# Adjacency chunks right of the diagonal are only summed in the first pass, and read again and transposed in the second part

## What was changed

In the first pass only the chunks with `c <= g // 2` (20 of 32) are transposed and stored; the other 12 are only summed. After the pass these 12 chunks are loaded from the adjacency matrix again by GpSimd, in three raw slots, their 24 units transposed by VectorE into six places (four of `tr`, two in the fourth slot of `araw`), multiplied from there and stored. The unit (g, g+1) of an even g lies in a kept chunk, and is multiplied in the first pass once `ys` of the group g+1 is there: 40 units in the first pass, 24 in the second part. The moments of the first normalisation move behind VectorE's third chunk, and ScalarE's first two row sums ahead of the normalisation. The two last row groups (7 and 6) are complete at the end of the first pass and need no addition.

```diff
+        in_araw = araw[:, SLOTS - 1]...            # two units in the fourth slot
+        units_t += [in_araw[:, i] for i in range(CHUNK_UNITS)]
+        PLACES_B = list(range(TSLOTS)) + [UT + i for i in range(CHUNK_UNITS)]
+        RAW_B = SLOTS - 1
...
-        units_a = [(g, j) for g in range(GROUPS) for j in range(GROUPS)]
+        def kept_chunk(g, c):
+            return c <= g // CHUNK_UNITS
+        part_b = [(g, c) for g in reversed(range(GROUPS)) for c in range(CHUNKS) if not kept_chunk(g, c)]
+        units_a = units_of([k for k in part_a if kept_chunk(*k)])
+        units_b = units_of(part_b)
...
             for n, (g, c) in enumerate(part_a):
                 if n >= SLOTS:
-                    gp.wait_ge(t_ready, CHUNK_UNITS * (n - SLOTS + 1))
-                    gp.wait_ge(part_dve, consumed[n - SLOTS][0])
-                    gp.wait_ge(part_act, consumed[n - SLOTS][1])
-                for quarter_pair in ((0, 2), (1, 3)):
...
+                    chunk_read(gp, n - SLOTS)
+                load_chunk(gp, g, c, c)
+            for m, (g, c) in enumerate(part_b):
+                if m < RAW_B:
+                    chunk_read(gp, len(part_a) - CHUNKS + m)
+                else:
+                    gp.wait_ge(t_ready, UNITS_A + CHUNK_UNITS * (m - RAW_B + 1))
+                load_chunk(gp, g, c, m % RAW_B)
...
-            for n in range(len(units_a)):
-                keep_unit(n)
-            for n in range(len(units_b)):
-                load_upper(n)
+            for n in range(len(units)):
+                keep_unit(n)
...
# VectorE, first pass
-                for j in range(c * CHUNK_UNITS, c * CHUNK_UNITS + CHUNK_UNITS):
-                    unit(g * GROUPS + j)
+                if kept_chunk(g, c):
+                    for j in range(c * CHUNK_UNITS, c * CHUNK_UNITS + CHUNK_UNITS):
+                        unit(number[g, j], araw[:, c])
...
+                if n == CHUNKS - 2:
+                    moments()
...
# VectorE, second part
-            for t in range(SPLIT_SQ[-1]):
+            v.wait_ge(part_dve, consumed[-1][0])
+            v.wait_ge(t_ready, UNITS_A)
+            for m in range(len(units_b)):
+                chunk = m // CHUNK_UNITS
+                raw = chunk % RAW_B
+                v.wait_ge(a_first_in[raw], (GROUPS + chunk // RAW_B + 1) * PER_LOAD)
+                unit(UNITS_A + m, araw[:, raw])
+                stages(m * U, m * U + U)
+            for t in range(len(units_b) * U, SPLIT_SQ[-1]):
                 stages(t, t + 1)
...
# TensorE, second part
-                first_unit(a_in[n % GROUPS], (n // GROUPS + 1) * DMA, ring[:, n % GROUPS], j, bank, j == g + 1, j == GROUPS - 1)
+                first_unit(t_ready, n + 1, units_t[unit_place[n]], j, order % 2, start, j == GROUPS - 1)
                 stages(k, k + U)
```

More of the change, by code:

```diff
@@ L168, in gnn_kernel @@
         ring_hi = tr_r[:]
+        in_araw = araw[:, SLOTS - 1].rearrange("p m k -> p (m k)").rearrange("p (j u k) -> p j u k", j=CHUNK_UNITS, u=U)
         units_t = [tr[:, i] for i in range(TSLOTS)] + [z[:, i] for z in units_z for i in range(2)]
         UT = len(units_t)
+        units_t += [in_araw[:, i] for i in range(CHUNK_UNITS)]
+        PLACES_B = list(range(TSLOTS)) + [UT + i for i in range(CHUNK_UNITS)]
+        RAW_B = SLOTS - 1
         ps = ctx.enter_context(nc.psum_tensor("ps", [P, 8, 512], F32))
@@ L185, in gnn_kernel @@
         a_in = [sem(f"a_in{i}") for i in range(GROUPS)]
-        at_out = [sem(f"at_out{i}") for i in range(UT)]
+        at_out = [sem(f"at_out{i}") for i in range(len(units_t))]
         u_used = sem("u_used")
@@ L272, in gnn_kernel, with units_of @@
         UNITS = GROUPS * GROUPS
-        def by_unit(tiles):
-            of = tiles.rearrange("p (u g) f -> p g u f", g=GROUPS)
-            return [of[:, j] for j in range(GROUPS)]
-        units_a = [(g, j) for g in range(GROUPS) for j in range(GROUPS)]
+        def kept_chunk(g, c):
+            return c <= g // CHUNK_UNITS
+        part_b = [(g, c) for g in reversed(range(GROUPS)) for c in range(CHUNKS) if not kept_chunk(g, c)]
+        def units_of(chunks):
+            return [(g, c * CHUNK_UNITS + i) for g, c in chunks for i in range(CHUNK_UNITS)]
+        units_a = units_of([k for k in part_a if kept_chunk(*k)])
+        units_b = units_of(part_b)
+        units = units_a + units_b
+        UNITS_A = len(units_a)
+        number = {k: n for n, k in enumerate(units)}
+        unit_place = [n % UT for n in range(UNITS_A)] + [PLACES_B[m % len(PLACES_B)] for m in range(len(units_b))]
         LATE = [U <= g < GROUPS - 1 for g in range(GROUPS)]
@@ L288, in used_before, with stores_before, last_before @@
             return (g2 - 1) * GROUPS + (j if g2 < GROUPS else 2 * j + 1 if g2 == GROUPS and j < TSLOTS else j + GROUPS - TSLOTS) + 1
[L290 to L309, removed]
+        order_a = []
+        for g in range(GROUPS):
+            order_a += [(g, j) for j in range(g + 1)]
+            if g % CHUNK_UNITS:
+                order_a.append((g - 1, g))
+        used_after = [None] * len(units)
+        for n, k in enumerate(order_a + units_b):
+            used_after[number[k]] = (n + 1) * U
+        TILES_A = len(order_a) * U
+        USED1 = len(units) * U
+        def stores_before(place, n):
+            return sum(unit_place[m] == place for m in range(n)) * DMA
+        def last_before(n):
+            return max((m for m in range(n) if unit_place[m] == unit_place[n]), default=None)
+        STORED = [stores_before(i, len(units)) for i in range(len(units_t))]
+        F1 = list(reversed(range(GROUPS)))
         PER_LOAD = QD * SPREAD * DMA
@@ L330, in gnn_kernel @@
         for g in F1[1:]:
-            ends.append(ends[-1] + U * (GROUPS - 1 - g))
+            ends.append(ends[-1] + U * CHUNK_UNITS * (CHUNKS - 1 - g // CHUNK_UNITS))
+        FIRST_B = CHUNK_UNITS
         LAG = 7
@@ L349, in wait_alone, with load_chunk, chunk_read @@
             eng.wait_ge(signal, value)
+        def load_chunk(gp, g, c, place):
+            for quarter_pair in ((0, 2), (1, 3)):
+                for first in range(SPREAD):
+                    for q in quarter_pair:
+                        gp.dma_start(araw[R * q + first:R * q + R:SPREAD, place],
+                                     adj_v[q, first:R:SPREAD, g // 2, g % 2, :, c]).then_inc(a_first_in[place], DMA)
+        def chunk_read(gp, n):
+            g, c = part_a[n]
+            if kept_chunk(g, c):
+                gp.wait_ge(t_ready, number[g, c * CHUNK_UNITS + 1] + 1)
+            gp.wait_ge(part_dve, consumed[n][0])
+            gp.wait_ge(part_act, consumed[n][1])
         def load_first(gp):
@@ L377, in keep_unit @@
             def keep_unit(n):
-                g, j = units_a[n]
+                g, j = units[n]
                 sp.wait_ge(t_ready, n + 1)
[L381 to L396, removed]
+                sp.dma_start(at[g, j], flat(units_t[unit_place[n]])).then_inc(at_out[unit_place[n]], DMA)
             def load_unit(g2, j, place=None):
@@ L433, in _ @@
                 sp.wait_ge(z_out[p], GROUPS // 2 * QD * DMA)
+            for i in range(len(units_t)):
+                sp.wait_ge(at_out[i], STORED[i])
             for q in range(QD):
                 sp.dma_start(hw_sb[R * q:R * q + R], hw_tv[q]).then_inc(hw_in, DMA)
-            for i in range(UT):
-                sp.wait_ge(at_out[i], STORED[i])
             for n in range(SLOTS // 2):
@@ L517, in _ @@
                 gp.wait_ge(at_out[i], STORED[i])
-                last = max(n for n in range(len(units_a)) if n % UT == i and used_after[n])
-                gp.wait_ge(t_used, used_after[last])
+                gp.wait_ge(t_used, max(used_after[n] for n in range(UNITS_A) if unit_place[n] == i))
             gp.memset(sq_rows[2 * R:P].bitcast(F32), 0.0).then_inc(sq_clear, 1)
@@ L592, in _ @@
         def _(act):
-            act.wait_ge(var_ready, 1)
-            act.activation(tmp32[:], tmp32[:], ACT.Sqrt).then_inc(sqrt_done, 1)
-            act.wait_ge(ln_ready, 1)
             def normalize(g):
@@ L600, in normalize @@
                     act.activation(hs[:, t], xs[:, t], ACT.Relu, bias=negmr[:, t:t + 1], scale=tmp32[:, t:t + 1]).then_inc(h_done, 1)
[L602 to L605, removed]
             n_sums = 0
@@ L644, in keep_partial @@
             def keep_partial(g):
-                act.wait_ge(t_used, used_after[g * GROUPS + g])
+                act.wait_ge(t_used, used_after[number[g, g | 1]])
                 act.activation(xs_m[g], by_block(acc[g % 2]), ACT.Copy).then_inc(acc_read, 1)
+            row_sums(0, 0)
+            row_sums(0, 2)
+            act.wait_ge(var_ready, 1)
+            act.activation(tmp32[:], tmp32[:], ACT.Sqrt).then_inc(sqrt_done, 1)
+            act.wait_ge(ln_ready, 1)
+            normalize(0)
+            act.wait_ge(wt_mm, 1)
+            act.activation(ws_t[:], ps_z[:, 0:F], ACT.Copy).then_inc(wt_ev, 1)
```

(88 more changed lines are left out.)

## The computation

```python
def _lap_mul(A, x):
    d = 1.0 / jnp.sqrt(jnp.sum(A, axis=-1))
    return d[:, None] * (A @ (d[:, None] * x))

h = jnp.maximum(_layernorm(x), 0.0)
# first layer
z = leaky_relu(_lap_mul(adj, h) @ W1 + b1, 0.1)
d2 = sq[:, None] + sq[None, :] - 2.0 * (z @ z.T)      # sq = sum(z * z)
S = exp(-sqrt(max(d2, 0) + 1e-10) / 2.0)
S = the 4 largest of each row, 0 elsewhere
x = x + _lap_mul(S + adj, h) @ W2 + b2
# second layer
h = jnp.maximum(_layernorm(x), 0.0)
x = x + h @ W_self.T + (adj @ h) @ W_neigh.T + b
```

## The kernel as it stood

| | |
|---|---|
| median of 3 runs | 1271.79 us |
| profiled execution | 1267.75 us, span 1266.1 us |
| PE busy | 971.3 us (77%) |
| VectorE (DVE) busy | 797.8 us (63%) |
| ScalarE (ACT) busy | 543.0 us (43%) |
| GpSimd (POOL) busy | 610.1 us (48%) |
| moved by DMA | 357.74 MB |
| of it hardware queue q1 | 273.11 MB, 56.8% of 16 engines' span |
| of it software queue q0 | 80.00 MB, 21.4% of 16 engines' span |

### One profiled run, no edit

How to read it: one execution, slowest core, us unless ns; L and a number is a source line. 1 busy time by engine, 2 the same in 40 slices (tenths; PEclk the granted TensorE clock), 3 DMA queues, 4 the chain that set the end, 5 groups by cost and what they waited for, 6 DMA issues and landing times.

```text
span 1266.1 us, 12653 instructions
## 1 busy us (share of the span) xinstructions
PE 971.3 (77%) x3506; PEld 650.9 (51%) x3506; DVE 797.8 (63%) x825; ACT 543.0 (43%) x1089; POOL 610.1 (48%) x913
## 2 busy tenths in 40 slices
PE   0141343654767799989999999479999999899998
PEld 0121122222333354467777777246666667688886
DVE  0946466455355131149999999856655557778885
ACT  0532432443633132145555555434343333677663
POOL 9798787787851000013444444558878874000000
PEclk9975776877887899989999999789999999899999
DMA  9999999999996967168433333589798888599993
GB/s 224 313 356 356 364 358 352 367 358 343 369 369 252 382 238 263 64 185 297 153 149 149 149 149 149 215 281 378 286 351 304 313 306 318 215 363 385 380 383 118
DMA packets 115654, 357.74 MB, mean 283 GB/s; under 512 B 34464, under 2 KB 59808, under 8 KB 87456
## 3 DMA queue, kind: packets, MB, share of 16 engines
q1 hardware_dynamic: 59296, 273.11, 56.8%
q0 software_dynamic: 47104, 80.00, 21.4%
q10 hardware_dynamic: 9216, 4.20, 1.2%
HBM read 250.02 MB, written 106.95 MB: 282 GB/s over the span
## 4 chain that ended last, share of the span: by engine, by line
PE 37%; DMA 20%; DVE 17%; POOL 14%; issue 7%; ACT 2%; SPq 1%; POOLq 1%; ACTq 0%; DVEq 0%
DMA araw<-in_adj_dram 17%; PE ps L1116 7%; POOL araw L361 7%; PE ps L1226 6%; PE ps L1227 6%; PE ps L1228 6%; POOL zt_lo L578 5%; PE ps L1235 4%; DVE m L948 3%; DVE bmax L935 3%; DVE i L950 3%; DVE part L851 2%; PE ps L1205 2%; DVE tr L836 1%; POOL t_st L501 1%
## 5 line engine op out<-in xcount | busy, mean ns | idle before, releaser
L361 POOL DMA_DIRECT2D araw<-in_adj_dram x512 | 302.2, 599 | 62.0 <-ACTq L622 22.4
L1060 DVE TENSOR_TENSOR araw_r<-araw,tr_r 128x2048 fp32r<-128x2048 f32 x96 | 217.8, 2289 | 99.7 <-ACT tr_r L724 71.8
L724 ACT ACTIVATE tr_r<-araw 128x2048 fp32r<-128x2048 f32 x96 | 181.5, 1910 | 85.5 <-DMA araw<-transposed 40.4
L578 POOL DMA_INDIRECT zt_lo<-neighbour_table,idx_st x128 | 175.9, 1374 | 45.8 <-issue 39.8
L699 ACT ACTIVATE araw<-ps,nsq 128x1024 f32<-128x1024 f32 x128 | 142.8, 1117 | 113.2 <-PE ps L1208 94.7
L618 ACT ACTIVATE ps<-araw 128x256 f32<-128x256 f32 x304 | 111.4, 366 | 62.9 <-DMA araw<-in_adj_dram 62.9
L1235 PE MATMUL ps<-araw,ys 128*128 128x512 f32 x256 | 116.9, 600 | 17.6 <-DVE ys L983 17.6
L851 DVE TENSOR_REDUCE part<-araw 128x16 f32<-128x4096 f32 x13 | 57.4, 4414 | 106.2 <-DMA araw<-in_adj_dram 106.2
L1205 PE MATMUL ps<-sq_rows,pick 128*128 128x512 f32 x256 | 102.1, 399 | 17.0 <-POOL zs_lo L489 7.6
L1226 PE MATMUL ps<-araw_r,zt_hi 128*128 128x512 f32 x256 | 101.7, 397 | 3.7 <-DVE araw_r L1060 3.7
L1116 PE MATMUL ps<-araw,ys 128*128 128x512 f32 x224 | 101.3, 602 | 1.5 <-DMA araw<-transposed 1.5
(11 more groups left out here) (153 smaller groups left out, 1658.6 us busy)
## 6 DMA issues: line engine op xcount, KB each, us to landing
araw<-transposed SPq DMA_DIRECT2D x156, 1024.0 KB
araw<-in_adj_dram POOLq DMA_DIRECT2D x512, 128.0 KB, 20.6
keys_scratch<-araw SPq DMA_DIRECT2D x64, 512.0 KB, 4.2
transposed<-tr SPq DMA_DIRECT2D x28, 1024.0 KB, 8.3
transposed<-unit_zt_hi SPq DMA_DIRECT2D x12, 1024.0 KB, 9.1
transposed<-unit_zt_lo SPq DMA_DIRECT2D x12, 1024.0 KB, 9.3
transposed<-unit_sq_rows SPq DMA_DIRECT2D x12, 1024.0 KB, 9.7
xs<-in_x_dram SPq DMA_DIRECT2D x64, 64.0 KB, 2.0
```

What stands on the lines that cost most here:

```text
L361: gp.dma_start(araw[R * q + first:R * q + R:SPREAD, c], adj_v[q, first:R:SPREAD, g // 2, g % 2, :, c]).then_inc(a_first_in[c], DMA)
L578: gp.indirect_dma_start(out=gath[:, i, u, k, :], out_offset=None, in_=table, in_offset=bass.IndirectOffsetOnAxis(ap=idx_st[:, i, u * TOPK ...
L724: act.activation(ring_hi[:, place % TSLOTS], ring[:, j], ACT.Copy).then_inc(hi_done, 1)
L1060: v.tensor_tensor(ring_lo[:, j], ring[:, j], ring_hi[:, place % TSLOTS].bitcast(F32), ALU.subtract).then_inc(lo_done, 1)
```

## Forecast, written ahead of the run

First pass DMA-bound, ending at about 350 us; second part turning from PE-bound to DMA-bound, 140 + 5 us to about 495 us; distances at 507 to 512 us, 35 to 40 us earlier. Predicted 1235 us, between 1216 and 1256 us.

## Measured

Run time went down by 3.5%.

The changed kernel took 1224.70 us in the median of 4 runs (1222.23 to 1230.48), the kernel before 1272.54 us in 4 runs of the same comparison: a ratio of 0.9645, 95% interval 0.9608 to 0.9681. It is 48 us faster. Its profiled execution took 1223.94 us, with a span of 1222.1 us.

A forecast was written before the change was run, and what follows sets the result against it.

The forecast's parts named there:

- 25.2 MB at 70 us: First pass: 12 chunks (24 units of 1 MiB) no longer stored, 25.2 MB at some 360 GB/s, save 70 us.
- 15 to 20 us would be given back: First pass: GpSimd's 512 issues at 598 ns, 306 us, come near as a floor and take back 15 to 20 us.
- the order at the start: Start of the first pass: the prediction's sum gave the reordering no term and no time.
- a backlog would give most of the gap back: A follow-up's expectation, first pass of the kernel before: closing GpSimd's 8.2 us issue gap gains only 0 to 5 us.
- Its end was forecast at 350 us: First pass: its end moves from about 399.5 us to about 350 us.
- The second part turned from PE-bound to DMA-bound: Second part: 50.3 MB take 140 us, above 115 us of GpSimd issues and 83 us of PE plus stages.
- 140 us of transfers plus 5 us for a stall: Second part: 350 + 140 + 5 puts the last unit's multiplication at about 495 us.
- The stall of VectorE: Second part: first finishing stage waits for the store of hw, delaying transposes; loads stop for perhaps 10 us.
- The tail: After the last unit at about 495 us: distances 12 us later or so, at 507 to 512 us.
- The strongest way to the other side: Second part: each chunk needs its slot's whole turn, 15 us or more; 12 chunks take 190 us, kernel about 1275 us.

## Afterwards

### Why the prediction was right, and where it missed

**The main cause.** The kernel is 48 us faster because its first pass, bound by the DMA engines, no longer stores the 12 chunks right of the diagonal (of 32, each 512 rows by 1024 columns). With the stores of those chunks nearly left out of the kernel before, and nothing else touched in the pass, the kernel took 1218.2 us against 1269.6 us, and the last row sum of the pass moved from 399.5 to 350.8 us. This part of the prediction was right. It priced 25.2 MB at 70 us (360 GB/s), of which 15 to 20 us would be given back as GpSimd's issues come near; but the run still stored one sixteenth, so that it left out 23.6 MB, or 66 us; 48.7 us were measured, so 17 us were given back. There GpSimd issued 320 loads without a pause from 49.9 to 237.8 us, and between 100 and 200 us the DMA engines moved 332 GB/s.

**Two limits side by side.** Where nothing holds it, GpSimd issues a load every 588 ns, in the changed kernel as in the one with nearly no stores. In the changed kernel it issues 464 loads on end, up to 276.6 us, with DMA shares of 0.98 to 1.04 beside it. With nearly all stores left out of the changed kernel, the last row sum came at 308.0 us, just behind the pass's last issue at 305 us; in the changed kernel it comes at 340.9 us. So the pass keeps 33 us above GpSimd's floor, and these are still the stores that are left. Most of it is time to land: the pass's last issue ends at 309.8 us in the changed kernel, only 5 us above the floor, and its data lands some 31 us later. The page "Perfetto Trace Analysis" of the Trainium skill (What "DMA-bound" means) names both as things that a DMA-bound kernel can be bound on: the DMA engines themselves, or the sequencer that issues, whose track is then solid with issues. Here the traces show both side by side, and it takes the run without stores (308.0 us against 340.9 us) to see what each holds.

**The step that failed: the order at the start had no term in the sum.** The change also moves VectorE's moments of the first normalisation behind its third chunk, and two row sums of ScalarE ahead of the normalisation. The prediction counted nothing for it. Before, VectorE waited for `x` until 31.3 us and made its moments first. Its transposes of the first chunk ended at 45.4 us, and ScalarE's sum of the same chunk, which came behind the normalisation, at 49.4 us. GpSimd needs both before it reuses the slot, and paused from 41.9 to 50.1 us. In the kernel before, the new order alone brought 7.9 us (1261.7 us against 1269.6 us); with the old order put back, the changed kernel took 1232.0 us against 1224.7 us. The time is not made up, though the DMA share is 1.04 later: the first 100 us moved 297 GB/s before and 320 GB/s with the new order. The expectation that a backlog would give most of the gap back (0 to 5 us faster) missed. How much comes from the pause and how much from the stores that start 20 us sooner is open, as both came with the same run. This is most of the 10.3 us by which the forecast of 1235 us was too high: without the new order the changed kernel is 3 us below it. In the pass itself a second miss covered part of this one. Its end was forecast at 350 us; with the old order the last sum ended at 352.3 us, with the new one at 345.3 us.

**The pieces add up.** Of the last row sum's 58.6 us, the stores alone make 48.7 us and the new order alone 9.2 us (399.5 to 390.3 us), together 57.9 us. Nothing is left for the 24 transposes that VectorE no longer does in the pass (2.3 us each): the DMA engines bind there, not VectorE. In whole times, 51.3 us for the stores and 7.9 us for the order, less the 11.8 us by which the second part is longer, make 47.4 of the 48 us.

**The second part turned from PE-bound to DMA-bound, as forecast.** It reads 24 units' worth of the matrix and stores as much, where it read 28 units from device memory; forecast were 140 us of transfers plus 5 us for a stall. From the end of the last row sum (345.3 us) to the end of the last unit's product (491.0 us) it took 146 us. That the sum fits so closely is in part luck: the last load had landed after 136 us, at 481.2 us, and the other 9.7 us are its transposes and the product of the last units, for which the sum had no term. The rows of the DMA engines between 345 and 481 us of the changed kernel:

```profile
DMA  9999999999999999999999999999999999999982
...
DMA packets 18069, 48.57 MB, mean 357 GB/s; under 512 B 8873, under 2 KB 9385, under 8 KB 14990
...
q0 software_dynamic: 14031, 23.06, 54.1%
q1 hardware_dynamic: 3455, 25.17, 45.5%
```

With nearly all stores left out it fell, up to the first distance, from 155.4 to 128.3 us. The price of this turn, 11.8 us against the 143.6 us of before, is more than the new order gives, and keeps the kernel above the 1218.2 us of the run that only left stores out.

**The stall of VectorE was there in form, and no cost of it shows.** The prediction let the loads stop for perhaps 10 us, because the first finishing stage waits for the store of `hw`. These are VectorE and GpSimd there:

```profile
360.94 2.31 DVE L840 STREAM_TRANSPOSE tr<-araw 128x2048 f32<-128x2048 f32 x1 [7.12 <-PE ps L1145]
366.12 1.13 DVE L905 SCALAR_TENSOR_TENSOR z_st<-ps,dinv,bias 128x128 f32<-128x128 f32 x4 [2.87 <-PE ps L1186]
```

```profile
363.55 28.20 POOL L367 DMA_DIRECT2D araw<-in_adj_dram  x48 [19.85 <-DVE tr L840]
```

The stage waited 2.9 us; a transpose waited 7.1 us, for a place that PE was still reading; and GpSimd paused for 19.9 us, as its slots were full. But the DMA share stayed at 1.02 to 1.05 in each stretch of 10 us from 340 to 380 us, with 355 GB/s on the average of the four. The engines had queued loads, and stores, to work on.

**The tail was sized too long.** From the end of the last unit's product to the distances it is 9.7 us (491.0 to 500.7 us). The prediction said 12 us or so, but put the start of the distances at 507 to 512 us, 12 to 17 us behind its 495 us; it is the other thing that made the forecast too high. The strongest way to the other side, 15 us or more a chunk, didn't come: in the 136 us from the pass's last sum to the last landing the loads of 11 chunks were moved (23.06 MB above), 12.4 us a chunk, where its load and its stores of 4.2 MB alone are 11.7 us at 357 GB/s.

### What to carry to other kernels

When one part of a change takes bytes out of a DMA-bound stage, price the other parts too, and the smallest edits first at the stage's beginning: whoever frees the first buffer and makes the first result there sets when the streams of loads and stores get going, and the order of that work was worth 7.9 us in the one kernel and 7.3 us in the other. Moving work from a DMA-bound stage into one that TensorE bounds is worth the difference of the two: 58.6 us gained in the pass (9 of them by the order), 11.8 us paid behind it. Before more bytes are taken out, find the floor that comes next; a run with the stores nearly left out gives it (for the pass, 33 us lower here).

### What the runs showed of the hardware

The time of a load from issue to landing says how much is queued ahead of it, which the DMA share doesn't: the share is 1.03 to 1.04 between 100 and 300 us in the kernel before and in the changed one, but the median time to land of a load there is 22.2 us in the first and 12.0 us in the second. GpSimd's loads of 128 KB are the same in all kernels, and so is the time of an issue (596 to 598 ns). In the first two fences the kernel before and the changed one, in the third the changed one with nearly no stores (issues, KB each, median us to landing):

```profile
araw<-in_adj_dram POOLq DMA_DIRECT2D x512, 128.0 KB, 20.6
```

```profile
araw<-in_adj_dram POOLq DMA_DIRECT2D x704, 128.0 KB, 10.1
```

```profile
araw<-in_adj_dram POOLq DMA_DIRECT2D x704, 128.0 KB, 3.5
```

The stores are issued by SyncE, the loads by GpSimd, and still the loads of the changed kernel land three times as fast (3.5 against 10.1 us) with hardly a store beside them. "DMA: Bandwidth & Descriptors" of the Trainium skill (Issuing engines are not separate DMA queues) says that transfers of all issuing engines run on the same 16 DMA engines and interleave; these traces agree. A busy GpSimd doesn't show it: its issue is as long either way.

With hardly a store beside them the loads left the DMA engines at a share of 0.91 and 268 GB/s, with GpSimd busy without a pause; loads and stores together reached 364 GB/s at 1.03.

One rate for all bytes, such as the 360 GB/s of the prediction, hides that the two kinds cost differently. In the 136 us of the second part shown above, GpSimd's queue q0 (the loads) moved 23.06 MB in 54.1% of the engines' time, 313 GB/s of its share, and q1 (here the stores, all but a little) 25.17 MB in 45.5%, 407 GB/s. In the pass of the kernel before, from 100 to 399 us, the same working gives 303 and 412 GB/s. A byte of these stores takes about a quarter less of the engines' time than a byte of the loads.
